# Four gated cross-attention layers with mixtures of experts: masks of odd units on VectorE, rows normalised by another engine, routing transfers spread

## The diff under test

In both long attentions every odd unit leaves out the mask's matmul. VectorE adds the mask itself, head by head, with an operation that writes the negated masked scores to E and takes their minimum along the row; ScalarE then takes the exponential of E in place with scale -1, and the score bank is free as soon as VectorE is done. The attention's own rows are normalised one group further ahead. In layer 3 the rows for the routing are normalised by GpSimd instead of VectorE, and the eight transfers of a group are sent one by one at given units of the following group. In the second attention VectorE normalises all rows that enter; GpSimd keeps those for the router. The last layer's stage copies the rows of one group instead of two.

```diff
@@ GpSimd, long attentions
+            def send(n, i):
+                if route and n >= 3:
+                    g.wait_ge(s["sc_ready"], n * UG + SEND[i])      # SEND = (0, 1, 3, 6, 7, 9, 11, 12)
+                    route.scatter(g, n - 3, [i])
             for n in range(NG):
+                send(n, 1)
                 if n + 1 < NG:
                     split("k", n + 1)
-                if route and n >= 2:
-                    route.complete(g, n - 2)
+                send(n, 2)
                 if route:
                     fold(n)
+                send(n, 3)
                 if n + 1 < NG:
                     split("q", n + 1)
-                if route and n >= 2:
-                    route.scatter(g, n - 2, range(2))
+                for i in range(4, 8):
+                    send(n, i)
                 if n:
                     tail.gpsimd(g, n - 1, (n - 1) % 2)
+                if route and n:
+                    g.wait_ge(tail.rstd_done, n + 2)
+                    if n >= 3:
+                        g.wait_ge(s["aux_full"], turn_of["rows", n - 3] + 1)
+                    route.normalise(g, nc.gpsimd, n - 1)
+                    route.complete(g, n - 1)
                 if route and n >= 2:
-                    route.scatter(g, n - 2, range(2, route.PUTS))
+                    route.scatter(g, n - 2, [0])
+            if route:
+                route.scatter(g, NG - 3, range(1, route.PUTS))
             tail.gpsimd(g, NG - 1, (NG - 1) % 2)
@@ VectorE, long attentions
+            normalise(1)
             def maximum(k):
                 v.wait_ge(s["sc_ready"], k + 1)
-                nc.vector.tensor_reduce(negm[:, k % 4, :], sc[k % 2][:].rearrange("p (h k) -> p h k", h=NHG),
-                                        AX.X, ALU.max, negate=True).then_inc(s["max_ready"], 1)
+                if k % 2 == 0:
+                    nc.vector.tensor_reduce(negm[:, k % 4, :], sc[k % 2][:].rearrange("p (h k) -> p h k", h=NHG),
+                                            AX.X, ALU.max, negate=True).then_inc(s["max_ready"], 1)
+                else:
+                    if k >= 4:
+                        v.wait_ge(s["pt_ready"], k - 3)
+                    for h in range(NHG):
+                        cols = slice(h * 128, (h + 1) * 128)
+                        ins = nc.vector.tensor_tensor_reduce(E[k % 4][:, cols], sc[k % 2][:, cols], mneg[:], -1.0, 3.0e38,
+                                                             ALU.add, ALU.min, negm[:, k % 4, h:h + 1])
+                    ins.then_inc(s["max_ready"], 1)
...
+                    if n + 2 < NG and w == AHEAD:                   # AHEAD = 6
+                        if n:
+                            v.wait_ge(s["aux_full"], turn_of["x", n] + 1)
+                        normalise(n + 2)
                     if n + 1 < NG:
-                        if w == 0:
-                            normalise(n + 1)
...
-                    if n and route and w == NORMALISE:
-                        v.wait_ge(tail.rstd_done, n + 2)
-                        v.wait_ge(tail.var_ready, n + 1)
-                        if n >= 3:
-                            v.wait_ge(s["aux_full"], turn_of["rows", n - 3] + 1)
-                        route.normalise(v, n - 1)
@@ ScalarE, long attentions
                 for h in range(NHG):
+                    cols = slice(h * 128, (h + 1) * 128)
+                    if k % 2 == 0:
+                        ins = nc.scalar.activation(e[:, cols], sc[k % 2][:, cols], ACT.Exp, bias=negm[:, k % 4, h:h + 1])
+                    else:
+                        ins = nc.scalar.activation(e[:, cols], e[:, cols], ACT.Exp, bias=negm[:, k % 4, h:h + 1], scale=-1.0)
@@ TensorE, long attentions
                 if k >= 2:
-                    t.wait_ge(s["exp_done"], k - 1)
+                    t.wait_ge(s["exp_done" if k % 2 == 0 else "max_ready"], k - 1)
...
-                nc.tensor.matmul(sc[k % 2][:], p.ident16[:], mneg[:].unsqueeze(1).to_broadcast([128, NHG, 128]),
-                                 start=False, stop=True).then_inc(s["sc_ready"], 1)
+                if k % 2 == 0:
+                    ins = nc.tensor.matmul(sc[k % 2][:], p.ident16[:], mneg[:].unsqueeze(1).to_broadcast([128, NHG, 128]),
+                                           start=False, stop=True)
+                ins.then_inc(s["sc_ready"], 1)
@@ second attention, GpSimd
-                if t + 2 < NG:
-                    g.wait_ge(s["xnT_ps"], t + 1)
-                    normalise(nc.gpsimd, xn_of(t + 2), t + 2).then_inc(s["xn_ready"], 1)
@@ second attention, VectorE
                 if renewed:
                     steps.need(stats)
                     stats = tail.combine(v, n4, n4 % 2, steps)
+                if t + 2 < NG:
+                    v.wait_ge(s["xnT_ps"], t + 1)
+                    normalise(nc.vector, xn_of(t + 2), t + 2).then_inc(s["xn_ready"], 1)
@@ last layer, GpSimd
-            for m in LAST:
-                route.complete(g, m)
+            route.complete(g, NG - 1)
             for m in LAST:
                 route.scatter(g, m)
```

More of the change, by code:

```diff
@@ L1008, in prepare, with normalise @@
         nc.gpsimd.tensor_tensor(self.rw[:], self.rw[:], self.rw0[:], ALU.subtract).then_inc(self.const_done, 1)
-    def normalise(self, v, m):
-        nc, p, u = self.st.nc, self.p, m % 2
+    def normalise(self, eng, ops, m):
+        p, u = self.p, m % 2
         if m >= 2:
-            v.wait_ge(self.scattered[u], 16 * self.PUTS * (m // 2))
+            eng.wait_ge(self.scattered[u], 16 * self.PUTS * (m // 2))
         if m == 0:
-            v.wait_ge(self.const_done, 7)
+            eng.wait_ge(self.const_done, 7)
         for j in range(GB):
             b = m * GB + j
-            ins = nc.vector.tensor_scalar(self.XR[u][:, j, 0, 1:D], p.X[:, b, 1:D], p.mean[:, b:b + 1], p.rstd[:, b:b + 1],
-                                          ALU.subtract, ALU.mult)
+            ins = ops.tensor_scalar(self.XR[u][:, j, 0, 1:D], p.X[:, b, 1:D], p.mean[:, b:b + 1], p.rstd[:, b:b + 1],
+                                    ALU.subtract, ALU.mult)
         ins.then_inc(self.xr_ready, 1)
@@ L1111, in stage_attn @@
     ROUTE_PUT = {"logits": 1, "ranks": 9} if route else {}
-    PICK, SLOT, NORMALISE = 2, 10, 15
+    PICK, SLOT, NORMALISE, AHEAD = 2, 10, 15, 6
+    SEND = (0, 1, 3, 6, 7, 9, 11, 12)
     TURN, ATTEND, DIVIDE = 2, 4, 8
@@ L1499, in exponent @@
                 a.wait_ge(s["max_ready"], k + 1)
-                if k >= 4:
+                if k >= 4 and k % 2 == 0:
                     a.wait_ge(s["pt_ready"], k - 3)
                 for h in range(NHG):
-                    ins = nc.scalar.activation(e[:, h * 128:(h + 1) * 128], sc[k % 2][:, h * 128:(h + 1) * 128],
-                                               ACT.Exp, bias=negm[:, k % 4, h:h + 1])
+                    cols = slice(h * 128, (h + 1) * 128)
[3 more added lines that the diff above has]
+                        ins = nc.scalar.activation(e[:, cols], e[:, cols], ACT.Exp, bias=negm[:, k % 4, h:h + 1], scale=-1.0)
                 ins.then_inc(s["exp_done"], 1)
@@ L1604, in scores @@
                 if k >= 2:
-                    t.wait_ge(s["exp_done"], k - 1)
-                nc.tensor.matmul(sc[k % 2][:], QS[n % 2][:, hg, j * 128:(j + 1) * 128],
-                                 p.KS[n % 2][:, hg, :, j * 128:(j + 1) * 128], start=True, stop=False)
-                nc.tensor.matmul(sc[k % 2][:], p.ident16[:], mneg[:].unsqueeze(1).to_broadcast([128, NHG, 128]),
-                                 start=False, stop=True).then_inc(s["sc_ready"], 1)
+                    t.wait_ge(s["exp_done" if k % 2 == 0 else "max_ready"], k - 1)
+                ins = nc.tensor.matmul(sc[k % 2][:], QS[n % 2][:, hg, j * 128:(j + 1) * 128],
+                                 p.KS[n % 2][:, hg, :, j * 128:(j + 1) * 128], start=True, stop=k % 2 == 1)
+                if k % 2 == 0:
+                    ins = nc.tensor.matmul(sc[k % 2][:], p.ident16[:], mneg[:].unsqueeze(1).to_broadcast([128, NHG, 128]),
+                                           start=False, stop=True)
+                ins.then_inc(s["sc_ready"], 1)
             def turn(k):
@@ L1970, in stage_l2_attn @@
                                     "sc_ready", "max_ready", "exp_done", "pt_ready", "pt_moved", "po_ready", "x_new",
-                                    "W_in", "xn_first", "xf_ready", "xfT_ps", "rot_ready", "logits", "L_ready")}
+                                    "W_in", "xf_ready", "xfT_ps", "rot_ready", "logits", "L_ready")}
         block = st.block()
@@ L1996, in _ @@
             credit(g, (tail.rstd_done, 2))
-            for t in range(NG + 4):
-                if t + 2 < NG:
-                    g.wait_ge(s["xnT_ps"], t + 1)
-                    normalise(nc.gpsimd, xn_of(t + 2), t + 2).then_inc(s["xn_ready"], 1)
[L2001 to L2005, removed]
+            for n in range(NG):
+                tail.gpsimd(g, n, n % 2)
```

(9 more changed lines are left out.)

## The program it belongs to

```python
x = x + tanh(g_xattn[1]) * L1_xattn(layernorm(x), ctx, ctx)        # 16 heads of 8, rope, causal mask
x = x + tanh(g_ffn[1])   * L1_ffn(layernorm(x))                    # all 16 experts, top 2 gates
x = x + tanh(g_xattn[2]) * L2_xattn(layernorm(x), ctx, ctx)        # one head of 128, no mask, no weights
x = x + tanh(g_ffn[2])   * L2_ffn(layernorm(x))                    # 8 experts pick 32 rows of each sequence
x = x + tanh(g_xattn[3]) * L3_xattn(layernorm(x), ctx, ctx, mask)  # 16 heads of 8, mask over the keys
x = x + tanh(g_ffn[3])   * L3_ffn(layernorm(x))                    # top 2 of 8 experts for each row
# L1 and L3 attention, each head:
scores = q @ k.T / sqrt(8); scores = where(mask == 0, -big, scores)
out = softmax(scores) @ v
```

## Baseline

| | |
|---|---|
| median of 3 runs | 1939.56 us |
| profiled execution, its own time | 1950.32 us |
| span of the profile | 1948.1 us |
| busy: PE / DVE / ACT / POOL | 1622.9 / 1264.2 / 1207.5 / 787.8 us |
| maxima of the first long attention (128 of them) | 703.4 to 961.0 us |
| second attention, first to last normalisation of rows | 1145.9 to 1207.8 us |
| maxima of the last long attention (128 of them) | 1450.4 to 1704.7 us |
| last layer's own 16 routing transfers, start of the first to start of the last | 1734.17 to 1752.54 us |

### Profiler output for the unedited kernel

One profiled execution on the slowest core, in us unless ns is written; L12 is line 12 of the kernel. 1 busy time (PEld: TensorE's weight loads), 2 busy tenths in 40 slices (PEclk: granted clock), 3 DMA queues, 4 the chain that ended last, 5 costly groups with the idle time before them and its releaser, 6 DMA issues. The chain is left out here.

```text
span 1948.1 us, 39067 instructions
## 1 busy us (share of the span) xinstructions
PE 1622.9 (83%) x12668; PEld 1203.8 (62%) x12668; DVE 1264.2 (65%) x3383; ACT 1207.5 (62%) x4191; POOL 787.8 (40%) x763
## 2 busy tenths in 40 slices
PE   4399999589999668989789967899639999849993
PEld 3345554379999635666578956445526666627992
DVE  5499998388888765667657744312436877745554
ACT  2189998189999546878757743333228788813443
POOL 2145555145555441212057867001321445343443
PEclk9799999589999888999989976899769999958996
DMA  3320000110000043333192020200045453342224
GB/s 126 83 96 1 1 1 1 34 45 2 1 2 2 28 100 80 90 92 85 27 290 97 1 87 4 90 0 1 1 101 144 116 163 107 91 158 62 61 63 144
DMA packets 65607, 130.29 MB, mean 67 GB/s; under 512 B 10638, under 2 KB 27073, under 8 KB 63289
## 3 DMA queue, kind: packets, MB, share of 16 engines
q1 hardware_dynamic: 55418, 106.96, 19.3%
q10 hardware_dynamic: 5616, 12.06, 2.0%
q0 software_dynamic: 4384, 8.89, 1.3%
HBM read 92.77 MB, written 52.53 MB: 75 GB/s over the span
## 5 line engine op out<-in xcount | busy, mean ns | idle before, releaser
L1503 ACT ACTIVATE L_E<-L_sc,L_negm 128x128 f32<-128x128 f32 x1024 | 300.4, 405 | 126.5 <-DVE L_negm L1376 125.7
L599 POOL TENSOR_TENSOR B_E<-B_E,B_r 128x512 f32<-128x512 f32 x256 | 268.0, 1047 | 267.3 <-DVE B_r L581 267.3
L593 ACT ACTIVATE B_E<-B_logits,B_m 128x32 f32<-128x32 f32 (+1 forms) x1792 | 364.3, 374 | 9.2 <-DVE B_m L562 8.1
L1376 DVE TENSOR_REDUCE L_negm<-L_sc 128x4 f32<-128x512 f32 x256 | 174.6, 684 | 91.2 <-PE L_sc L1608 82.5
L1606 PE MATMUL L_sc<-KS,L_QS 128*128 128x512 f32 x256 | 141.7, 554 | 68.8 <-DMA L_QS<-L_qsplit 49.8
L562 DVE TENSOR_REDUCE B_m<-B_logits 128x16 f32<-128x512 f32 (+1 forms) x256 | 172.6, 674 | 38.0 <-PE B_logits L553 30.7
L576 DVE TENSOR_REDUCE B_r<-B_E 128x16 f32<-128x512 f32 (+1 forms) x256 | 172.7, 675 | 2.4 <-POOL B_E L599 1.3
L1511 ACT ACTIVATE L_PT<-L_pt 128x512 f32<-128x512 f32 x256 | 166.9, 654 | 0.6 <-PE L_pt L1616 0.6
L1616 PE MATMUL L_pt<-ident,L_E 128*128 128x128 f32 x1024 | 157.4, 277 | 1.6 <-ACT L_PT L1511 1.6
L551 PE MATMUL B_logits<-B_phihi,B_xhi 128*128 128x512 f32 x256 | 153.3, 599 | 5.6 <-ACT B_E L593 2.9
L1616 PEld LDWEIGHTS L_pt<-ident,L_E 128*128 128x128 f32 x1024 | 124.2, 143 | 24.1 <-ACT L_E L1503 2.1
(11 more groups left out here) (354 smaller groups left out, 3724.6 us busy)
## 6 DMA issues: line engine op xcount, KB each, us to landing
route_rows<-in_F_fill SPq DMA_DIRECT2D x33, 516.0 KB, 20.5
KS<-L_ksplit SPq DMA_DIRECT2D x192, 64.0 KB
L_QS<-L_qsplit SPq DMA_DIRECT2D x42, 256.0 KB
F_xg<-route_rows SPq DMA_DIRECT2D x71, 64.5 KB, 1.9
ew<-in_expert_w SPq DMA_DIRECT2D x1, 4096.0 KB, 15.4
L_cT<-in_ctxT SPq DMA_DIRECT2D x16, 256.0 KB
L_ksplit<-L_khi SPq DMA_DIRECT2D x16, 256.0 KB, 2.0
L_ksplit<-L_klo SPq DMA_DIRECT2D x16, 256.0 KB, 2.3
```

What stands on the lines that cost most here:

```text
L593: ins = nc.scalar.activation(e[:, cols], self.bank(k)[:, cols], ACT.Exp, bias=self.m[:, k % 4, g:g + 1])
L599: self.st.nc.gpsimd.tensor_tensor(e, e, self.r[:, k % 2, :].unsqueeze(2) .to_broadcast([128, self.ng, self.size]), ALU.mult).then_inc(self ...
L1376: nc.vector.tensor_reduce(negm[:, k % 4, :], sc[k % 2][:].rearrange("p (h k) -> p h k", h=NHG), AX.X, ALU.max, negate=True).then_inc(s["ma ...
L1503: ins = nc.scalar.activation(e[:, h * 128:(h + 1) * 128], sc[k % 2][:, h * 128:(h + 1) * 128], ACT.Exp, bias=negm[:, k % 4, h:h + 1])
```

## Forecast, written ahead of the run

The prediction took TensorE to set the pace in both long attentions and GpSimd to be busiest in the second. It summed 1939.6 - 12 - 8 - 10 + 2 = 1912 us, with a range of 1893 to 1940.

## Timing with the edit

The kernel now needs 1.2% more time.

The changed kernel is slower: 1965.23 us median (1961.39 to 1972.34, 10 runs) against 1941.72 us (1932.99 to 1953.1, 10 runs) in the same session, a ratio of 1.0117 with a 95% interval of 1.0091 to 1.0143. The two profiled executions are only 13.8 us apart (spans of 1948.1 and 1961.9 us), since that of before lay 8.6 us above its median.

The account below looks back on a forecast made before the run.

Parts of the forecast that it names:

- TensorE sets the pace; its saving of 14.7 us counts nearly in full.: Both long attentions: dropping the mask's matmul from 64 of 128 units saves TensorE at most 14.7 us each; first counted 12.
- Four operations of 1.1 us instead of a maximum of 0.69.: Odd units of both long attentions: VectorE pays 0.43 us more per unit, 27 us per attention, at 0.28 us per operation.
- The strongest way to the other side: New operations cost 0.5 us each, VectorE binds the last attention, which loses some 25 us; time near 1955 us; no own chance.
- The sign of the forecast: Whole kernel: faster by over 1% at chance 0.62, within 1% at 0.27, slower by over 1% at 0.11.
- In the last attention the mask still gains 8 us.: Last long attention: VectorE comes to about 90%, waits eat part of the 14.7 us saving, so 8 us counted.
- 2 us at the stage's end: End of the last attention: GpSimd's four normalisations of 0.80 us and eight transfers may cost 2 us.
- The second attention gains 10 us.: Second attention: 18.8 us of GpSimd's work, 24 row normalisations, go to VectorE, idle half the time; 10 us counted.

## Looking back

### Why the prediction was wrong

It forecast 1912 us, faster by 1.4%. The kernel took 1965.23 us against 1941.72, a ratio of 1.0117.

**Main cause: in the last attention, VectorE's operations in front of the maxima of units 5 to 7 are blocked while GpSimd folds the last layer's weights, and the change put more of VectorE's work, and in another order against GpSimd, just there.** The stage went from 254.9 to 270.7 us. With GpSimd's folding cut from 512 to 8 columns for seven of eight experts (that kernel leaves out the rest of these weights), and everything else as in the changed kernel, it took 255.8 us, and the kernel fell from 1965.23 to 1954.33 us. The cut shows what the fold costs the changed kernel. What it costs the kernel before was not measured, so how much of the 15.8 us is newly blocked work stays open. The groups of VectorE in this stage show which operations are stretched; L_xn are the normalisations of the attention's own rows, R_L and R_work steps of the routing (line, engine, operation, names, shapes, count, then busy us, mean ns, idle before). Before:

```profile
L1328 DVE TENSOR_SCALAR L_xn<-X,mean,rstd 128x128 f32<-128x128 f32 x24 | 6.5, 331 | 0.0
...
L1082 DVE TENSOR_TENSOR R_work<-R_work,R_tables 128x32 f32<-128x32 f32 x12 | 5.4, 452 | 0.0
...
L1087 DVE SCALAR_TENSOR_TENSOR R_L<-R_oh,R_L 128x32 f32<-128x32 f32 x6 | 3.5, 590 | 0.8 <-DVE L_t1q L1367 0.8
```

After:

```profile
L1344 DVE TENSOR_SCALAR L_xn<-X,mean,rstd 128x128 f32<-128x128 f32 x24 | 13.3, 611 | 0.0
L1087 DVE SCALAR_TENSOR_TENSOR R_L<-R_oh,R_L 128x32 f32<-128x32 f32 x6 | 6.0, 1004 | 0.8 <-DVE L_t1q L1384 0.8
...
L1082 DVE TENSOR_TENSOR R_work<-R_work,R_tables 128x32 f32<-128x32 f32 x12 | 3.2, 268 | 0.0
```

With the folding cut:

```profile
L1345 DVE TENSOR_SCALAR L_xn<-X,mean,rstd 128x128 f32<-128x128 f32 x24 | 8.1, 401 | 0.0
...
L1082 DVE TENSOR_TENSOR R_work<-R_work,R_tables 128x32 f32<-128x32 f32 x12 | 2.2, 185 | 0.0
...
L1087 DVE SCALAR_TENSOR_TENSOR R_L<-R_oh,R_L 128x32 f32<-128x32 f32 x6 | 1.4, 228 | 0.8 <-DVE L_t1q L1385 0.8
```

The sum of stretched work grew little: two kinds, the rows and R_L, got much longer, but others, as R_work here, got shorter. The rows and the five routing steps L1080, L1082, L1086, L1087 and L1089 together were busy 27.5 us before, 30.6 after and 20.6 with the folding cut. It is the place that costs: from unit 4's scores to unit 8's a group took 8.54 us before, 10.40 after and 8.48 with the folding cut, 1.86 of the 2.58 us by which a group got longer (33.25 to 35.83 us, groups 2 to 6).

Point by point:

- **"TensorE sets the pace; its saving of 14.7 us counts nearly in full."** This step failed. TensorE's busy share of 92% was read as a limit. In the first attention it worked 16.3 us less (241.36 to 225.03) and the stage got 3.5 us shorter; without the mask's change, but with rows ahead, it took 253.8 us, so the mask has no saving there that stands out from the runs. The units at the start of a group do get about 0.2 us faster each, but at its end TensorE loses this again: from unit 15's scores to the next group's it is 4.47 us, 3.37 before (middle of five groups) and 3.28 with the mask back on TensorE. Its freed time went in good part into waits of its transposes for ScalarE's exponentials and copies, which it hardly had before (who waits for whom, total us, times, longest; 770 to 965 us). Before:

```profile
PEld L_pt L1616 <- ACT L_E L1503: 1.0, 1, 1.0
...
PE L_pt L1616 <- ACT L_PT L1511: 0.8, 1, 0.8
```

After:

```profile
PEld L_pt L1643 <- ACT L_E L1529: 16.3, 15, 1.7
PE L_pt L1643 <- ACT L_PT L1536: 14.4, 27, 1.4
```

- **"Four operations of 1.1 us instead of a maximum of 0.69."** The price was even too high: an operation takes 286 ns, but they start 0.21 us apart, so four take 0.92 us. The strongest way to the other side, 0.5 us each, did not happen, though it named the right stage: the last attention got longer while the first gained little. The sign of the forecast failed elsewhere.
- **"In the last attention the mask still gains 8 us."** On the kernel before, the mask alone made that stage 6.4 us longer (261.3 us). Averaged over the stage VectorE had room; at units 4 to 7, where q, the routing's picks and three maxima crowd, it had none: that stretch went from 8.54 to 9.13 us a group. An average over a window hid the place.
- **Rows ahead and routing on GpSimd were given no price in the sum but 2 us at the stage's end.** This was the largest omission. Rows and routing without the mask cost the last attention 10.7 us (265.6 us). Of the 15.8 us, normalising the rows at unit 0 again gave back 5.1, putting the routing back 5.4 and putting the mask back on TensorE 5.1, each alone and by one trace; identical code differed by as much between two traces of the first attention (249.6 and 254.8 us). The normalisations cost nothing new in work; they were moved from unit 0 to unit 6, beside GpSimd's fold. The routing's change took work off VectorE and still cost time; the trace shows the fold's first operation now beside R_L from its start (1.33 us against 0.67), and with the routing alone put back R_L took 0.68 us again.
- **The 2 us that GpSimd's normalisations and transfers may cost at the stage's end came out in size, partly by luck.** From the last scores to the last layer's first normalisation it is 20.3 us after and 18.3 before, and GpSimd's last power stands right behind the last transfer, as forecast. But with the mask alone on VectorE, and the routing as before, it was 19.3 us already.
- **"The second attention gains 10 us."** It gained nothing that can be told: from its first normalisation to layer 2's first expert matmul, three kernels without this part (that before among them) took 90.3 to 93.4 us, five with it 90.2 to 94.2. GpSimd's 18.8 us were real, but 20 of the 24 normalisations lay before the chain that ends the stage starts. That chain is its power and router normalisation for each group, and its first link came no earlier: 23.4 us after the first normalisation before (1169.31), 24.0 after (1172.07), now with GpSimd idle 25.07 us ahead of it:

```profile
1172.07 1.01 POOL L208 TENSOR_TENSOR rstd<-A_mv,mhalf 128x4 f32<-128x4 f32 x1 [25.07 <-DVE A_mv L201]
```

A part of the loss is TensorE's clock, probably as a consequence of the waits. The last attention before ran at a granted clock of 1.00 in every 10 us window from 1460 to 1710 us; after, five such windows between 1520 and 1690 us stand at 0.83, one of them here:

```profile
1590.00:1600.00 10.00, 8.36 (x96) 6.43 (x95) 8.14 (x37) 7.18 (x21) 6.70 (x7) 0.83 0.41 88
```

That is a mean of 2.4 GHz and a stretch at 1.2. In this window TensorE's weight loads waited 1.67 us for an exponential; with the folding cut they waited 1.09 us at the same place, and the clock was 1.00 in every such window from 1460 to 1700 us. For this group the price can be read from TensorE's transposes to unit 8's scores, the same work in both kernels. Before:

```profile
1590.87 0.63 PE L1616 MATMUL L_pt<-ident,L_E 128*128 128x128 f32 x4
...
1592.44 1.16 PE L1562 MATMUL L_aux<-L_W,L_cT 128*128 128x128 f32 x8
1593.35 0.48 PE L1606 MATMUL L_sc<-KS,L_QS 128*128 128x512 f32 x1
```

After:

```profile
1592.77 0.63 PE L1643 MATMUL L_pt<-ident,L_E 128*128 128x128 f32 x4 [1.39 <-ACT L_PT L1536]
...
1594.75 2.08 PE L1587 MATMUL L_aux<-L_W,L_cT 128*128 128x128 f32 x8
1596.48 0.77 PE L1631 MATMUL L_sc<-KS,L_QS 128*128 128x512 f32 x1
```

This work took 3.71 us instead of 2.48. From unit 7's scores to unit 8's it is 5.59 us here and 3.06 before, so about 1.2 of the 2.5 us are the clock and 1.3 the wait ahead of it. Over the stage the clock was 0.96, 0.99 before and 0.99 with the folding cut. How much of the 15.8 us is this was not separated; the clock is not all of the loss, since with the mask back on TensorE the stage ran at 0.99 and still took 265.6 us.

The Trainium skill, "SBUF — State Buffer", section "Who interferes with whom", says that VectorE and GpSimd share a pair of SBUF ports as an exclusive lock: a VectorE instruction with two SBUF inputs is blocked by a GpSimd instruction that reads SBUF and was there first, and tensor_scalar may be blocked as well, while tensor_reduce never is. The traces agree: R_L (both inputs in SBUF) took 1.33 us beside GpSimd's 1.28, one row normalisation up to 1.44 us, the 512 masked operations of both long attentions, which read one of their two sources from PSUM, 273 to 293 ns each, and the maxima never more than 693 ns.

What stays open: with the folding cut the last attention is back at its length of before, yet the kernel is still 0.47% slower (0.17 to 0.77). The two extra microseconds at the stage's end are part of it; the rest is not attributed. Nor do the traces place all that the mask costs: with the mask alone put back on TensorE the kernel took 1952.52 us, a ratio to before of 1.0025 (1.0001 to 1.0050), which undoes more of the loss than the 5.1 us of the last attention. Its profiled execution was 9.4 us shorter than that of the changed kernel, but the stretch ahead of the first attention, the same code, was alone 10.0 us shorter. The stretch from the start to the first long attention's first scores, which the change does not touch, took from 694.9 to 706.5 us in the profiles, so small remainders cannot be told from such differences.

### What to carry to other kernels

Where several engines hand units around, do not price a change by busy shares: take one unit's chain from the trace, find the place in the period where an in-order queue has no slack, and ask what the change puts there. Before work is moved on VectorE or GpSimd, look at what the other engine does at that moment: operations of 0.25 to 0.35 us became 1.3 to 1.4 us here, and putting four of them back by six units, with no work taken away, gave back about a third of a 15.8 us loss, by one trace. Here work taken off the busiest engine paid little, as the stage waited for a chain and not for that engine.

### What the hardware showed that was not expected

The masked reduction on VectorE shows as two instructions, a custom one of 286 ns for 128 columns and a read of the accumulator of 82 ns, which overlap so that four start 0.21 us apart: 0.92 us for 512 columns, against 0.69 for the plain maximum. ScalarE's exponential of 128 columns took longer from E in SBUF (405 ns mean) than from the score bank (374 ns): four take 1.28 us in place of 1.14 in this line pair of the last attention of the kernel after:

```profile
L1529 ACT ACTIVATE L_E<-L_E,L_negm 128x128 f32<-128x128 f32 x252 | 81.0, 405 | 19.7 <-DVE L_negm L1401 18.9
L1527 ACT ACTIVATE L_E<-L_sc,L_negm 128x128 f32<-128x128 f32 x255 | 72.9, 374 | 45.3 <-DVE L_negm L1394 45.2
```
